# Attention weighing with blocks of a as the stationary operand and v, with two columns of ones, as the moving one

## The chip, the cores and the metric

The kernel runs on all 8 NeuronCores of one Trainium2 chip, each core on its own sequence of 512 tokens by 256 features; the cores exchange nothing. The metric is the device time in microseconds of the slowest core. A run with the hardware profiler gives, besides, the start and end of each instruction on each engine: TensorE (PE, with its weight loads as PEld), VectorE (DVE), ScalarE (ACT), GpSimd (POOL), and SyncE (SP), which starts the transfers.

## What is computed

Two blocks, each with a layer norm, a mixer and an expert network that gates it: `x = x + mixer(xn) * silu(experts(xn))`. The change lies in the first mixer, an attention with a squared score in place of a softmax, 8 key heads with 2 query heads each, 128 features per head, causal:

```python
qk = jnp.einsum('bthd,bshd->bhts', q, k) * scale
a = qk ** DEG                                       # DEG = 2
gate = logG[:, :, :, None] - logG[:, :, None, :]
a = jnp.where(causal, a * jnp.exp(gate), 0.0)
norm = jnp.sum(a, axis=-1) + 1e-06
y = jnp.einsum('bhts,bshd->bthd', a, v)
y = y / jnp.transpose(norm, (0, 2, 1))[..., None]
return y.reshape(B, T, H * R * D) @ Wc + bc
```

## The kernel before

Each product of two float32 matrices is made of three matmuls on operands that were split into a rounded high part and a remainder (`product3`, L113 to L116: high by high, high by low, low by high), all in the 4-byte rounded type. ScalarE writes the high part, VectorE or GpSimd the remainder. `pe.matmul(out, stationary, moving)` loads its stationary operand anew each time.

The work of every engine is an order written out by hand, synchronised by semaphores; there is no scheduler. The stages are layer norm and projections, the attention over the 8 heads `h`, the 34 experts of the first network (`experts0`), then the second block.

In the attention, a pair (h, q), counted `i = 2 h + q`, goes through these steps. `scores` makes the transposed scores in three tiles (keys on the partitions, later queries alone, so 512, 384 and 256 + 128 columns) in two PSUM banks; VectorE multiplies the decay in (`apply_decay`); ScalarE squares twice, once into `a_hi`, once in full (`square`); GpSimd forms `a_lo`. Then the *weighing*: `weigh_high` multiplies `v_hi` and `v_lo` of each block of 128 keys (stationary) by the rows of `a_hi` (moving, 512, 384, 256 and 128 columns) into one bank of `acc_ps`, giving y transposed (features by tokens); `weigh_low` does `v_hi` by `a_lo`; `norm_high` and `norm_low` multiply a matrix of ones by `a_hi` and `a_lo` into `norm_ps`, which gives each token's sum on all partitions. In all 20 matmuls. ScalarE takes Ln and Exp of the sum (`log_norm` L937, `invert` L941), VectorE mends the inverse by a Newton step and applies it (`newton_a` L1348, `newton_b` L1353, `divide` L1358), ScalarE and VectorE split the result (`y_high`, `y_low`), and `output` multiplies it by the output weights.

Beside this, `project(h + 1, k)` makes the next head's two queries and its key in two banks in turn (`proj_ps`), split by `qk_high` (L919) and `qk_low` (L1331). In a round h of TensorE's loop stand: scores of q = 0, the weighing of the head before's second query, `project(h + 1, 1)`, scores of q = 1 with the weighing of q = 0 in pieces between them, `project(h + 1, 2)`, `project(h + 2, 0)`, and from h = 2 on one `output`.

## Time and profile before

| | |
|---|---|
| device time, median of 3 runs (lowest to highest) | 372.7 us (371.55 to 395.89) |
| the profiled execution: device time | 370.83 us |
| its span, slowest core (all cores) | 369.1 us (366.4 to 369.1) |
| TensorE matmul busy, share, instructions | 355.5 us, 96%, 2055 |
| TensorE weight loads busy | 313.7 us, 85%, 2055 |
| VectorE busy | 251.7 us, 68%, 464 |
| ScalarE busy | 236.6 us, 64%, 440 |
| GpSimd busy | 205.2 us, 56%, 187 |

Busy time of TensorE is the union of its matmul records. Matmuls are pipelined, so a record lasts longer than the step to the next matmul's start, and a busy TensorE is not one at its peak. Where steps are told below, they are differences of start times.

### The profile page before, as it was taken

How to read it: one execution, taken by the hardware profiler on the slowest of the kernel's cores; microseconds unless marked ns; L12 is line 12 of the kernel's file. 1: busy time of each engine (PE TensorE's matmuls, PEld its weight loads, DVE VectorE, ACT ScalarE, POOL GpSimd, SP SyncE). 2: the span in 40 equal slices, each digit the busy share in tenths (PEclk: the TensorE clock that was granted, in tenths of full speed). 3: DMA queues.
4: the chain of work that ended last, by engine and by line, in shares of the span. 5: the costliest groups of instructions: out<-in, count | busy, mean ns of one | idle time of the engine just before them, and what ended most of it. 6: DMA issues, size and time to landing. Idle time of an engine off the chain costs nothing.

```text
span 369.1 us, 5888 instructions; the slowest of 8 cores (366.4 to 369.1 us)
## 1 busy us (share of the span) xinstructions
PE 355.5 (96%) x2055; PEld 313.7 (85%) x2055; DVE 251.7 (68%) x464; ACT 236.6 (64%) x440; POOL 205.2 (56%) x187
## 2 busy tenths in 40 slices
PE   7999999999999999999999999999999999999993
PEld 6768888899999999999999889988998768888882
DVE  3494489978697977777675667576557859835443
ACT  2556898888888786747666567564858444645431
POOL 1633757847465666607777788771324555647521
PEclk9999999999999999999999999999999999999998
DMA  6324320311212101183877687964202276565101
GB/s 163 84 106 115 70 75 28 101 71 30 59 30 57 59 0 31 18 216 118 226 203 193 184 194 189 215 165 129 87 1 87 56 260 154 162 141 164 79 0 57
DMA packets 17676, 40.41 MB, mean 109 GB/s; under 512 B 2576, under 2 KB 3568, under 8 KB 17648
## 3 DMA queue, kind: packets, MB, share of 16 engines
q1 hardware_dynamic: 17648, 40.05, 40.6%
q8 instruction: 16, 0.26, 0.3%
q14 instruction: 12, 0.10, 0.1%
HBM read 39.40 MB, written 0.64 MB: 108 GB/s over the span
## 4 chain that ended last, share of the span: by engine, by line
PE 70%; DVE 9%; DMA 7%; ACT 7%; POOL 4%; issue 2%; SPq 1%; DVEq 0%; POOLq 0%; ACTq 0%
PE ring_ps L114 12%; PE ring_ps L115 11%; PE ring_ps L116 11%; PE acc_ps L114 5%; PE acc_ps L116 5%; PE acc_ps L115 5%; DMA w_raw<-in_w_e 3%; PE acc_ps L595 3%; PE one_ps L602 3%; PE acc_ps L578 3%; PE one_ps L586 3%; PE one_ps L114 2%; PE acc_ps L577 2%; PE one_ps L116 2%; PE one_ps L115 2%
## 5 line engine op out<-in xcount | busy, mean ns | idle before, releaser
L1586 POOL TENSOR_TENSOR w_lo<-w_raw,w_hi 128x512 fp32r<-128x512 f32 (+1 forms) x44 | 69.9, 1593 | 40.1 <-ACT w_hi L872 31.3
L114 PE MATMUL ring_ps<-xn_hi,w_hi 128*128 128x512 f32 (+1 forms) x184 | 72.2, 393 | 1.4 <-DVE scratch L1405 0.9
L1607 POOL TENSOR_TENSOR a_lo<-scratch,a_hi 128x512 fp32r<-128x512 f32 (+2 forms) x48 | 55.6, 1178 | 29.2 <-ACT scratch L931 29.2
L115 PE MATMUL ring_ps<-xn_lo,w_hi 128*128 128x512 f32 (+1 forms) x184 | 70.3, 382 | 0.0
L116 PE MATMUL ring_ps<-xn_hi,w_lo 128*128 128x512 f32 (+1 forms) x184 | 70.1, 381 | 0.0
L1618 POOL TENSOR_TENSOR scratch<-scratch 128x512 f32<-128x512 f32 x32 | 44.1, 1379 | 26.2 <-ACT scratch L962 26.1
L872 ACT ACTIVATE w_hi<-w_raw 128x512 fp32r<-128x512 f32 (+1 forms) x58 | 42.1, 729 | 3.7 <-DMA w_raw<-in_w_e 3.3
L114 PEld LDWEIGHTS ring_ps<-xn_hi,w_hi 128*128 128x128 f32 x184 | 34.7, 189 | 7.7 <-DVE scratch L1405 1.3
L116 PEld LDWEIGHTS ring_ps<-xn_hi,w_lo 128*128 128x128 f32 x184 | 34.6, 188 | 7.0
L1341 DVE TENSOR_TENSOR ring_ps<-ring_ps,scratch 128x512 f32<-128x512 f32 (+2 forms) x48 | 28.4, 604 | 17.6 <-PE ring_ps L116 15.0
L115 PEld LDWEIGHTS ring_ps<-xn_lo,w_hi 128*128 128x128 f32 x184 | 34.8, 189 | 4.9 <-issue 0.2
L955 ACT ACTIVATE a_hi<-scratch 128x512 fp32r<-128x512 f32 x20 | 12.7, 633 | 35.6 <-DVE scratch L1405 29.0
L1618 POOL TENSOR_TENSOR scratch<-scratch,v_hi 128x512 f32<-128x512 f32 x15 | 20.2, 1345 | 27.1 <-ACT scratch L979 23.4
L929 ACT ACTIVATE a_hi<-ring_ps 128x512 fp32r<-128x512 f32 (+2 forms) x48 | 25.5, 531 | 7.8 <-DVE ring_ps L1341 7.3
L962 ACT ACTIVATE scratch<-ring_ps 128x512 f32<-128x512 f32 x34 | 20.2, 595 | 14.7 <-PE ring_ps L116 14.7
L1405 DVE TENSOR_TENSOR ring_ps<-scratch,ring_ps 128x512 f32<-128x512 f32 x32 | 22.2, 694 | 9.6 <-POOL scratch L1618 9.4
L114 PE MATMUL acc_ps<-w_hi,a_hi 128*128 128x256 f32 x96 | 27.3, 284 | 0.7 <-DVE a_lo L1378 0.7
L116 PE MATMUL acc_ps<-w_hi,a_lo 128*128 128x256 f32 x96 | 27.2, 283 | 0.0
L115 PE MATMUL acc_ps<-w_lo,a_hi 128*128 128x256 f32 x96 | 27.2, 283 | 0.0
L931 ACT ACTIVATE scratch<-ring_ps 128x512 f32<-128x512 f32 (+2 forms) x48 | 25.7, 535 | 0.0
L1405 DVE TENSOR_TENSOR scratch<-scratch,ring_ps 128x512 f32<-128x512 f32 x15 | 10.3, 685 | 20.6 <-POOL scratch L1618 20.5
L1378 DVE TENSOR_TENSOR a_lo<-ring_ps,a_hi 128x512 fp32r<-128x512 f32 x24 | 16.5, 690 | 9.5 <-ACT a_hi L955 9.0
(274 smaller groups left out, 976.0 us busy)
## 6 DMA issues: line engine op xcount, KB each, us to landing
w_raw<-in_w_e SPq DMA_DIRECT2D x34, 256.0 KB, 4.6
scratch<-gates SPq DMA_DIRECT2D x16, 512.0 KB, 6.2
w_raw<-in_w_e SPq DMA_DIRECT2D x20, 384.0 KB, 3.8
v_hi<-gates SPq DMA_DIRECT2D x8, 512.0 KB, 6.5
w_raw<-in_w_qk SPq DMA_DIRECT2D x8, 384.0 KB, 5.2
wc_raw<-in_w_c SPq DMA_DIRECT2D x8, 256.0 KB, 2.7
scratch<-g_rows SPq DMA_DIRECT2D x7, 256.0 KB, 4.5
w_raw<-in_w_v SPq DMA_DIRECT2D x4, 256.0 KB, 4.2
```

The costliest lines, as they stand in the source:

```text
L114: pe.matmul(out, w_hi, x_hi, start=first, stop=False)
L115: pe.matmul(out, w_hi, x_lo, start=False, stop=False)
L116: return pe.matmul(out, w_lo, x_hi, start=False, stop=last)
L872: act.activation(w_tile(w_hi, p), w_raw[:, p % RAW_SLOTS, 0:width], ACT.Copy).then_inc(w_hi_ready, 1)
L929: act.activation(a_hi[:, there], score, ACT.Square, scale=DH ** -0.5).then_inc(a_hi_ready, 1)
L931: act.activation(att[:, there], score, ACT.Square, scale=DH ** -0.5).then_inc(squared, 1)
L962: act.activation(e_act[:, e % E_SLOTS], ex0.z_bank(e), ACT.Relu).then_inc(ex0.act_ready, 1)
L1341: dve.tensor_tensor(score, score, decay[:, h % 2, at:at + width], ALU.mult).then_inc(decayed, 1)
L1405: dve.tensor_tensor(h_out, act_in, z_in, ALU.mult).then_inc(ex.h_ready, 1)
L1586: pool.tensor_tensor(w_tile(w_lo, p), w_raw[:, p % RAW_SLOTS, 0:width], w_tile(w_hi, p).bitcast(F32), ALU.subtract).then_inc(w_lo_pool, 1)
L1607: pool.tensor_tensor(a_lo[:, at:at + width], att[:, at:at + width], a_hi[:, at:at + width].bitcast(F32), ALU.subtract).then_inc(a_ready, 1)
L1618: pool.tensor_tensor(act_io, act_io, ex.e_gate[:, r % (2 * ex.pairs)], ALU.mult).then_inc(ex.gated, 1)
```

## The change

The two operands of the weighing change places. Each of the ten causal blocks of 128 keys by 128 queries of `a_hi` or `a_lo` becomes a stationary operand, and the block's rows of v move: 128 columns, or 130 for `v_hi`, whose rows have got two columns of ones behind each head's features (`DN`). The products come out token by token (tokens on partitions), with the token's sum in column 128. The first block of tokens goes to `first_ps`, the other three to one bank of `acc_ps`. `norm_high`, `norm_low`, `log_norm`, `invert` and the Newton step go. `scale_y` on VectorE adds the epsilon, takes the reciprocal and scales y into SBUF (`y_tok`); `turn_y` on TensorE transposes it back, four blocks of 128, into the bank `turn_ps`, from where it is split as before. Since `turn_ps` takes a bank of the projections, these have one bank left from the fifth on (`proj_bank`). The order of the projections, of the splits and of the first experts' products is shifted.

```diff
-        v_hi, v_lo = sb("v_hi", [P, TT, HKV * DH], F32R), sb("v_lo", [P, TT, HKV * DH], F32R)
+        v_hi, v_lo = sb("v_hi", [P, TT, HKV * DN], F32R), sb("v_lo", [P, TT, HKV * DH], F32R)
+        norms = sb("norms", [P, REP, TT])
...
-        score_ps, proj_ps = ring_ps[:, 0:2], ring_ps[:, 2:4]
-        norm_ps, out_ps = one_ps[:, 0], one_ps[:, 1]
+        score_ps, turn_ps = ring_ps[:, 0:2], ring_ps[:, 3]
+        first_ps, out_ps = one_ps[:, 0], one_ps[:, 1]
...
+        def proj_bank(turn):
+
+            return ring_ps[:, 2 + turn % 2 if turn < 4 else 2]
+
+        def later_y(q):
+
+            return acc_ps[:, q, 0:(TT - 1) * DN].rearrange("p (t d) -> p t d", d=DN)
+
+        def first_y(q):
+
+            return first_ps[:, q * 2 * DH:q * 2 * DH + DN]
...
-                return ring_ps[:, (e * self.nz + n + 2 * (1 - self.stage)) % 4]
+                return ring_ps[:, (e * self.nz + n) % 4 if self.stage else Z_BANK[e % 4]]
...
-            sp.wait_ge(fixed, 3 * QH)
+            sp.wait_ge(y_turned, QH)
...
                 if k == 0:
                     wait_w(pe, "qk", h)
                     pe.wait_ge(xn_ready, HALVES)
-                after(pe, qk_ready, turn - 1)
+                after(pe, qk_ready, turn - 1 if turn <= 4 else turn)
                 for c in range(KC):
                     at = (c * (REP + 1) + n) * DH
-                    mm = product3(pe, proj_ps[:, turn % 2], w(w_hi, "qk", h, at), w(w_lo, "qk", h, at),
+                    mm = product3(pe, proj_bank(turn), w(w_hi, "qk", h, at), w(w_lo, "qk", h, at),
                                   xn_hi[:, c], xn_lo[:, c], c == 0, c == KC - 1)
                 mm.then_inc(qk_proj, 1)
...
-                after(pe, y_ready, i - 1)
+                after(pe, y_scaled, 2 * (i - 1))
                 for tile in range(NTILE):
                     pe.wait_ge(a_hi_ready, i * NTILE + tile + 1)
                     for j in sorted(TILE_KEYS[0][tile]):
-                        head, at, width = slice(h * DH, (h + 1) * DH), A_AT[q][j], width_of(j)
-                        pe.matmul(acc_ps[:, q, T - width:T], v_hi[:, j, head], a_hi[:, at:at + width], start=j == 0, stop=False)
-                        pe.matmul(acc_ps[:, q, T - width:T], v_lo[:, j, head], a_hi[:, at:at + width], start=False, stop=False)
-
-            def norm_high(h, q):
+                        for t in range(max(j, 1), TT):
+                            at = A_AT[q][j] + (t - j) * P
+                            pe.matmul(later_y(q)[:, t - 1], a_hi[:, at:at + P], v_hi[:, j, h * DN:(h + 1) * DN], start=j + t == 1, stop=False)
+                            pe.matmul(later_y(q)[:, t - 1, 0:DH], a_hi[:, at:at + P], v_lo[:, j, h * DH:(h + 1) * DH],
+                                      start=False, stop=False)
+
+            def weigh_low(h, q):
 
                 i = h * REP + q
-                after(pe, fixed, 3 * (i - 1) + 2)
-                for j in range(TT):
-                    at, width = A_AT[q][j], width_of(j)
-                    pe.matmul(norm_ps[:, T - width:T], ones_r[:, :], a_hi[:, at:at + width], start=j == 0, stop=False)
-
-            def weigh_low(h, q):
-
-                i = h * REP + q
+                at = A_AT[q][0]
+                after(pe, y_scaled, 2 * i)
+                pe.wait_ge(a_ready, i * NTILE + 1)
+                pe.matmul(first_y(q), a_hi[:, at:at + P], v_hi[:, 0, h * DN:(h + 1) * DN], start=True, stop=False)
+                pe.matmul(first_y(q)[:, 0:DH], a_hi[:, at:at + P], v_lo[:, 0, h * DH:(h + 1) * DH], start=False, stop=False)
+                pe.matmul(first_y(q), a_lo[:, at:at + P], v_hi[:, 0, h * DN:(h + 1) * DN], start=False, stop=True)
                 for tile in range(NTILE):
                     pe.wait_ge(a_ready, i * NTILE + tile + 1)
                     for j in sorted(TILE_KEYS[0][tile]):
-                        at, width = A_AT[q][j], width_of(j)
-                        pe.matmul(acc_ps[:, q, T - width:T], v_hi[:, j, h * DH:(h + 1) * DH], a_lo[:, at:at + width],
-                                  start=False, stop=j == TT - 1)
-
-            def norm_low(h, q):
-
-                for j in range(TT):
-                    at, width = A_AT[q][j], width_of(j)
-                    mm = pe.matmul(norm_ps[:, T - width:T], ones_r[:, :], a_lo[:, at:at + width], start=False, stop=j == TT - 1)
-                mm.then_inc(summed, 1)
+                        for t in range(max(j, 1), TT):
+                            at = A_AT[q][j] + (t - j) * P
+                            mm = pe.matmul(later_y(q)[:, t - 1], a_lo[:, at:at + P], v_hi[:, j, h * DN:(h + 1) * DN],
+                                           start=False, stop=j + t == 2 * TT - 2)
+                mm.then_inc(weighed, 1)
+
+            def turn_y(h, q):
+
+                i = h * REP + q
...
+                pe.wait_ge(y_scaled, 2 * i + 2)
+                if i:
+                    pe.wait_ge(y_ready, i)
+                else:
+                    pe.wait_ge(qk_ready, 4)
+                for t in range(TT):
+                    mm = pe.transpose(turn_ps[:, t * P:(t + 1) * P], y_tok[:, i % 2, t * P:(t + 1) * P], ident[:, :])
+                mm.then_inc(y_turned, 1)
...
                     weigh_high(h - 1, 1)
-                    if h in EARLY:
-                        weigh_low(h - 1, 1)
-                        norm_high(h - 1, 1)
-                    else:
-                        norm_high(h - 1, 1)
-                        weigh_low(h - 1, 1)
-                    norm_low(h - 1, 1)
+                    weigh_low(h - 1, 1)
+                    turn_y(h - 1, 0)
...
                     pe.wait_ge(out_added, TURN_AT - 1)
@@ -828,32 +853,32 @@
                 scores(h, 1, 0)
                 weigh_high(h, 0)
...
-                    z_products(ex0, 1)
-                else:
+                if h:
+                    turn_y(h - 1, 1)
+                if not last:
                     project(h + 1, 2)
                 scores(h, 1, 2)
                 weigh_low(h, 0)
+                if h >= 2:
+                    output(h // 2 - 1, h % 2)
                 if h + 2 < HKV:
                     project(h + 2, 0)
-                norm_low(h, 0)
-                if h >= 2:
-                    output(h // 2 - 1, h % 2)
             weigh_high(HKV - 1, 1)
-            norm_high(HKV - 1, 1)
             weigh_low(HKV - 1, 1)
-            norm_low(HKV - 1, 1)
+            turn_y(HKV - 1, 0)
+            z_products(ex0, 1)
+            z_products(ex0, 2)
+            turn_y(HKV - 1, 1)
 
...
+
+            experts0(3, last_output)
...
-                act.wait_ge(fixed, 3 * i + 3)
+                act.wait_ge(y_turned, i + 1)
                 if i >= Y_SLOTS:
                     act.wait_ge(out_ready, KC * ((i - Y_SLOTS) // (2 * REP) + 1))
-                act.activation(y_hi[:, i % Y_SLOTS], acc_ps[:, q], ACT.Copy).then_inc(y_hi_ready, 1)
+                act.activation(y_hi[:, i % Y_SLOTS], turn_ps, ACT.Copy).then_inc(y_hi_ready, 1)
...
                 last = h == HKV - 1
+                if not last:
+                    qk_high(h + 1, 0)
...
-                else:
-                    log_norm(h - 1, 1)
-                    invert(h - 1, 1)
...
+                if h:
+                    y_high(h - 1, 0)
                 square(h, 0, 2)
...
                     qk_high(h + 1, 1)
+                square(h, 1, 0)
...
+                else:
+                    y_high(h - 1, 1)
...
-                log_norm(h, 0)
-                invert(h, 0)
...
-            def newton_a(h, q):
+            def scale_y(h, q):
 
                 i = h * REP + q
-                dve.wait_ge(inv_raw, i + 1)
-                after(dve, fixed, 3 * i)
-                dve.scalar_tensor_tensor(out=norm_ps, in0=norm_ps, scalar=EPS_NORM, in1=inv[:, q], op0=ALU.add, op1=ALU.mult).then_inc(fixed, 1)
-
-            def newton_b(h, q):
-                i = h * REP + q
-                dve.wait_ge(fixed, 3 * i + 1)
-                dve.scalar_tensor_tensor(out=fix, in0=norm_ps, scalar=-2.0, in1=inv[:, q], op0=ALU.add, op1=ALU.mult).then_inc(fixed, 1)
-
-            def divide(h, q):
-                i = h * REP + q
-                dve.wait_ge(fixed, 3 * i + 2)
-                dve.scalar_tensor_tensor(out=acc_ps[:, q], in0=acc_ps[:, q], scalar=-1.0, in1=fix, op0=ALU.mult, op1=ALU.mult).then_inc(fixed, 1)
+                late, first, norm = later_y(q), first_y(q), norms[:, q]
+                dve.wait_ge(weighed, i + 1)
+                dve.tensor_scalar(norm[:, 1:TT], late[:, :, DH], EPS_NORM, None, ALU.add).then_inc(inv_steps, 1)
+                dve.tensor_scalar(norm[:, 0:1], first[:, DH:DH + 1], EPS_NORM, None, ALU.add).then_inc(inv_steps, 1)
+                dve.wait_ge(inv_steps, 3 * i + 2)
+                dve.reciprocal(norm, norm).then_inc(inv_steps, 1)
+                dve.wait_ge(inv_steps, 3 * i + 3)
+                after(dve, y_turned, i - 1)
+                dve.tensor_tensor(y_tok[:, i % 2, P:T].rearrange("p (t d) -> p t d", d=DH), late[:, :, 0:DH],
+                                  norm[:, 1:TT].unsqueeze(2).to_broadcast([P, TT - 1, DH]), ALU.mult).then_inc(y_scaled, 1)
+                dve.tensor_scalar(y_tok[:, i % 2, 0:P], first[:, 0:DH], norm[:, 0:1], None, ALU.mult).then_inc(y_scaled, 1)
...
-                dve.tensor_tensor(y_lo[:, i % Y_SLOTS], acc_ps[:, q], y_hi[:, i % Y_SLOTS].bitcast(F32), ALU.subtract).then_inc(y_ready, 1)
+                dve.tensor_tensor(y_lo[:, i % Y_SLOTS], turn_ps, y_hi[:, i % Y_SLOTS].bitcast(F32), ALU.subtract).then_inc(y_ready, 1)
...
+                if not last:
+                    qk_low(h + 1, 0)
+                apply_decay(h, 0, 0)
                 apply_decay(h, 0, 1)
...
                 if h:
-                    newton_a(h - 1, 1)
+                    y_low(h - 1, 0)
+                    scale_y(h - 1, 1)
                 if h == 0:
                     v_low(1, [3])
+                if not last:
+                    qk_low(h + 1, 1)
                 apply_decay(h, 1, 0)
-                if h:
-                    newton_b(h - 1, 1)
-                if not last:
-                    qk_low(h + 1, 0)
-                if h:
-                    divide(h - 1, 1)
                 if last:
                     copy_gates(0)
                 apply_decay(h, 1, 1)
-                if not last:
-                    qk_low(h + 1, 1)
                 if h:
                     split_wc(h - 1)
+                    y_low(h - 1, 1)
                 apply_decay(h, 1, 2)
-                if h:
-                    y_low(h - 1, 1)
                 if not last:
                     qk_low(h + 1, 2)
                 if h in ROUTE:
                     ROUTE[h]()
-                if h + 1 in EARLY:
-                    apply_decay(h + 1, 0, 0)
-                newton_a(h, 0)
-                newton_b(h, 0)
-                divide(h, 0)
+                scale_y(h, 0)
...
+            scale_y(HKV - 1, 1)
             y_low(HKV - 1, 0)
             add_output(HKV // 2 - 2, 1)
             split_wc(HKV - 1)
-            newton_a(HKV - 1, 1)
-            newton_b(HKV - 1, 1)
-            divide(HKV - 1, 1)
```

(The rest follows from this: the split of v writes around the ones, SyncE waits for `y_turned` instead of the last `fixed` before it goes on with the gates, the gates' tiles have one more dimension, and a memset of 64 ones in `v_hi` takes the place of one of 128 columns.)

On TensorE, in round 4, this is what stood at the weighing of the head before's second query, from the 256-wide key block to the end of `weigh_low` (out <- moving, stationary; `norm_low` follows with four more):

```order
L577 MATMUL acc_ps<-a_hi,v_hi 128x256
L578 MATMUL acc_ps<-a_hi,v_lo 128x256
L577 MATMUL acc_ps<-a_hi,v_hi 128x128
L578 MATMUL acc_ps<-a_hi,v_lo 128x128
L586 MATMUL one_ps<-a_hi,ones_r 128x512
L586 MATMUL one_ps<-a_hi,ones_r 128x384
L586 MATMUL one_ps<-a_hi,ones_r 128x256
L586 MATMUL one_ps<-a_hi,ones_r 128x128
L595 MATMUL acc_ps<-a_lo,v_hi 128x512
L595 MATMUL acc_ps<-a_lo,v_hi 128x384
L595 MATMUL acc_ps<-a_lo,v_hi 128x256
L595 MATMUL acc_ps<-a_lo,v_hi 128x128
```

In the changed kernel, at the same place, the last of nine pairs of `weigh_high`, then `weigh_low`, `turn_y` of the first query and the next scores:

```order
L601 MATMUL acc_ps<-v_hi,a_hi 128x130
L602 MATMUL acc_ps<-v_lo,a_hi 128x128
L611 MATMUL one_ps<-v_hi,a_hi 128x130
L612 MATMUL one_ps<-v_lo,a_hi 128x128
L613 MATMUL one_ps<-v_hi,a_lo 128x130
L619 MATMUL acc_ps<-v_hi,a_lo 128x130 x9
L632 MATMUL ring_ps<-ident,scratch 128x128 x4
L114 MATMUL ring_ps<-qk_hi 128x2x128
L115 MATMUL ring_ps<-qk_lo,qk_hi 128x2x128
L116 MATMUL ring_ps<-qk_hi,qk_lo 128x2x128
```

Twenty matmuls of falling width became thirty of 130 or 128 columns and four transposes, one behind another, up to the scores behind them.

On VectorE, in round 4, from the split of y of the head before's first query (each row with the semaphores that it waits for):

```order
L1363 TENSOR_TENSOR y_lo<-acc_ps,y_hi 128x512 [waits y_hi_ready]
L1341 TENSOR_TENSOR ring_ps<-ring_ps,scratch 128x512 [waits scored]
L1348 SCALAR_TENSOR_TENSOR one_ps<-one_ps,scratch 128x512 [waits fixed,inv_raw]
L1341 TENSOR_TENSOR ring_ps<-ring_ps,scratch 128x512 [waits scored]
L1353 SCALAR_TENSOR_TENSOR scratch<-one_ps,scratch 128x512 [waits fixed]
L1331 TENSOR_TENSOR qk_lo<-ring_ps,qk_hi 128x512 [waits qk_hi_ready]
L1358 SCALAR_TENSOR_TENSOR acc_ps<-acc_ps,scratch 128x512 [waits fixed]
L1341 TENSOR_TENSOR ring_ps<-ring_ps,scratch 128x384 [waits scored]
L1331 TENSOR_TENSOR qk_lo<-ring_ps,qk_hi 128x512 [waits qk_hi_ready]
```

And in the changed kernel, from the same split:

```order
L1368 TENSOR_TENSOR y_lo<-ring_ps,y_hi 128x512 [waits y_hi_ready]
L1355 TENSOR_SCALAR norms<-acc_ps 128x3 [waits weighed]
L1356 TENSOR_SCALAR norms<-one_ps 128x1
L1358 RECIPROCAL norms<-norms 128x4 [waits inv_steps]
L1361 TENSOR_TENSOR scratch<-acc_ps,norms 128x384 [waits y_turned,inv_steps]
L1363 TENSOR_SCALAR scratch<-one_ps,norms 128x128
L1338 TENSOR_TENSOR qk_lo<-ring_ps,qk_hi 128x512 [waits qk_hi_ready]
L1348 TENSOR_TENSOR ring_ps<-ring_ps,scratch 128x512 [waits scored]
L1348 TENSOR_TENSOR ring_ps<-ring_ps,scratch 128x384 [waits scored]
```

The three passes of 512 columns that stood between the decays are now one block of five smaller instructions behind `y_low`, and the split of a projection stands behind that block, ahead of the decay of the second query's first tile.

## Rows read from the trace of the kernel before

**Rows 1.** Stretches view over the attention heads, all engines.

```profile
core 0: us, PE busy (x) PEld busy (x) DVE busy (x) ACT busy (x) POOL busy (x), PEclk, DMA share, GB/s
38.00:161.30 123.30, 122.97 (x745) 112.11 (x743) 99.27 (x184) 99.41 (x202) 75.33 (x83) 1.00 0.22 55
```

**Rows 2.** Waits of TensorE, same stretch (total us, times, longest).

```profile
PE ring_ps L114 <- DVE qk_lo L1331: 0.3, 1, 0.3
```

**Rows 3.** Time line of TensorE (start, length in us): last weighing's start and end.

```profile
158.16 0.40 PE L577 MATMUL acc_ps<-a_hi,v_hi 128*128 128x512 f32 x1
...
161.29 0.44 PE L114 MATMUL ring_ps<-xn_hi,w_hi 128*128 128x512 f32 x1
161.57 0.39 PE L115 MATMUL ring_ps<-xn_lo,w_hi 128*128 128x512 f32 x1
161.80 0.40 PE L116 MATMUL ring_ps<-xn_hi,w_lo 128*128 128x512 f32 x1
```

**Rows 4.** Time line of TensorE: narrow matmuls at the end of a weigh_high.

```profile
150.79 0.28 PE L578 MATMUL acc_ps<-a_hi,v_lo 128*128 128x256 f32 x1
150.91 0.23 PE L577 MATMUL acc_ps<-a_hi,v_hi 128*128 128x128 f32 x1
150.97 0.27 PE L578 MATMUL acc_ps<-a_hi,v_lo 128*128 128x128 f32 x1
151.08 0.39 PE L114 MATMUL ring_ps<-qk_hi 128*128 128x384 f32 x1
151.31 0.34 PE L115 MATMUL ring_ps<-qk_lo,qk_hi 128*128 128x384 f32 x1
151.48 0.34 PE L116 MATMUL ring_ps<-qk_hi,qk_lo 128*128 128x384 f32 x1
```

**Rows 5.** Time line of the weight loads, same place.

```profile
150.91 0.19 PEld L578 LDWEIGHTS acc_ps<-a_hi,v_lo 128*128 128x128 f32 x1
151.02 0.19 PEld L114 LDWEIGHTS ring_ps<-qk_hi 128*128 128x128 f32 x1
151.13 0.19 PEld L115 LDWEIGHTS ring_ps<-qk_lo,qk_hi 128*128 128x128 f32 x1
```

**Rows 6.** Time line of TensorE: the second router's matmuls, and those behind.

```profile
269.31 0.96 PE L513 MATMUL acc_ps<-rw,scratch 128*128 128x16 f32 x8
270.13 0.36 PE L114 MATMUL ring_ps<-xn_hi,w_hi 128*128 128x256 f32 x1
270.33 0.28 PE L115 MATMUL ring_ps<-xn_lo,w_hi 128*128 128x256 f32 x1
```

**Rows 7.** Time line of TensorE: eight transposes, and the matmuls behind.

```profile
326.81 1.04 PE L503 MATMUL one_ps<-ident,x 128*128 128x128 f32 x8
327.61 0.48 PE L114 MATMUL ring_ps<-xn_hi,w_hi 128*128 128x512 f32 x1
327.93 0.39 PE L115 MATMUL ring_ps<-xn_lo,w_hi 128*128 128x512 f32 x1
```

**Rows 8.** Groups by line and shape, VectorE, attention heads.

```profile
line engine op names shapes xcount | busy us, mean ns | idle before us <-releasers
L1331 DVE TENSOR_TENSOR qk_lo<-ring_ps,qk_hi 128x512 fp32r<-128x512 f32 x21 | 14.3, 681 | 1.5 <-ACT qk_hi L919 1.4
L1358 DVE SCALAR_TENSOR_TENSOR acc_ps<-acc_ps,scratch 128x512 f32<-128x512 f32 x15 | 10.4, 695 | 0.3
L1341 DVE TENSOR_TENSOR ring_ps<-ring_ps,scratch 128x384 f32<-128x384 f32 x15 | 8.3, 556 | 0.0
L1280 DVE RECIPROCAL rt_stat<-rt_stat 128x4 f32<-128x4 f32 x1 | 0.2, 178 | 0.0
```

**Rows 9.** The same for ScalarE.

```profile
L919 ACT ACTIVATE qk_hi<-ring_ps 128x512 fp32r<-128x512 f32 x21 | 12.9, 614 | 0.4
L937 ACT ACTIVATE scratch<-one_ps,eps_norm 128x512 f32<-128x512 f32 x15 | 10.4, 693 | 9.4 <-PE one_ps L602 9.4
L941 ACT ACTIVATE scratch<-scratch 128x512 f32<-128x512 f32 x15 | 9.5, 633 | 0.5
```

More of the change, by code:

```diff
@@ L642, in z_products @@
             def z_products(ex, e):
[L644 removed]
+                if ex.stage == 0 and e == 1:
                     pe.wait_ge(squared, QH * NTILE)
@@ L1330, in qk_low @@
                 dve.wait_ge(qk_hi_ready, turn + 1)
-                dve.tensor_tensor(qk_lo[there], proj_ps[:, turn % 2], qk_hi[there].bitcast(F32), ALU.subtract).then_inc(qk_ready, 1)
+                dve.tensor_tensor(qk_lo[there], proj_bank(turn), qk_hi[there].bitcast(F32), ALU.subtract).then_inc(qk_ready, 1)
             def apply_decay(h, q, tile):
```

90 lines of the change are left out of this document (35 added, 55 removed).

## Prediction

> **What bounds the kernel now.** I read first the stretches view over the attention heads, from 38.0 us (the second weighing) to 161.3 us (the end of the last), then the view of waits for the same stretch. TensorE is busy for 122.97 of 123.30 us at a granted clock of 1.00, VectorE and ScalarE for 99 us each, GpSimd for 75 us [rows 1]. The waits view holds a single wait of TensorE, 0.3 us [rows 2]. So the stage is TensorE's own stream from end to end. Work taken off VectorE or ScalarE here shortens nothing by itself, and what counts is how long TensorE takes from the start of one matmul to the start of the next. Durations do not tell that, since a matmul's record runs on under the next ones; the time line of TensorE does, by its starts.
>
> The time line shows two rules. Where matmuls are wide, the step from start to start follows the columns: 0.23 us for 512 [rows 3], 0.17 us for 384, 0.12 us for 256 [rows 4]. Where they are 128 wide it does not go on falling. The pair of 128-wide matmuls at 150.91 and 150.97 steps 0.06 us and then 0.11 us [rows 4]. The weight loads say why: every matmul has one, also where it has the same stationary operand as the one ahead, and the loads for this pair and for the next matmuls start at 150.91, 151.02 and 151.13, 0.11 us apart [rows 5]. A narrow matmul ahead of a wide one hides one load; after that the load of 128 columns of 4-byte weights, 0.11 us, is the step. The clearest row is the router's: eight matmuls of only 16 columns run from 269.31 to 270.13, and the 256-wide matmul behind them still steps 0.20 us instead of 0.12 us [rows 6]. With that debt the eight cost 0.82 + 0.08 = 0.90 us, 0.112 us each, for 16 columns. Eight transposes of 128 columns give (0.80 + 0.32 - 0.23) / 8 = 0.111 us [rows 7]. So 0.112 us is the floor of a matmul with a fresh 128x128 stationary of 4-byte values, whatever moves.
>
> **The change part by part.** *Removed from TensorE.* A weighing is 20 matmuls today: eight in weigh_high, four each in norm_high, weigh_low, norm_low, of 512, 384, 256 and 128 columns. The last one stands in one piece: it starts at 158.16, the matmul behind it at 161.29, and that one steps 0.28 us where 0.23 us is usual [rows 3]. With this debt it costs 3.13 + 0.05 = 3.18 us. There are 16 (8 heads by 2 queries): 50.9 us. The 0.3 us wait of rows 2 is not part of it.
>
> *Added to TensorE.* A weighing becomes 30 matmuls of 130 or 128 columns: 18 in weigh_high, 12 in weigh_low, each with a block of a as its stationary. They stand in unbroken runs, 30 plus the four of turn_y for a head's second query (first order rows), 18, 12 and 4 for its first. Their columns alone would take 0.06 us each, the step of the 128-wide matmul whose load was hidden [rows 4]; their loads take 0.112 us. A run of 30 has no wide matmul to hide loads behind, so I take the load: 480 x 0.112 = 53.8 us. The bounds are 0.06 and 0.115 us, the latter the pair of rows 4 with its debt, (0.17 + 0.23 - 0.17) / 2. Turning y back is four transposes per weighing, in the same form as rows 7: 64 x 0.112 = 7.2 us, all on TensorE's stream. Together 61.0 us, against 50.9 us: +10.1 us.
>
> *VectorE and ScalarE.* Per weighing ScalarE loses Ln and Exp, 693 + 633 ns; VectorE loses three passes of 695 ns and gets two adds and a reciprocal of a few columns (about 0.18 us each, as the 4-column reciprocal) and two scalings of 384 and 128 columns, the first near the 556 ns of a 384-wide product out of PSUM, the second some 0.23 us [rows 8, 9]. That is about 1.3 us for 2.1 us. Both engines were below 81% busy and TensorE did not wait for them [rows 1, 2], so I count nothing. What hides the chain of scale_y is TensorE's own work: turn_y of the second query comes after scores, a projection and an 18-matmul run.
>
> *One bank instead of two for the projections.* From the fifth projection on each waits for the split of the one just ahead (proj_bank, and qk_ready up to turn instead of turn - 1), since turn_ps takes the other bank. The split is ScalarE's 614 ns and VectorE's 681 ns [rows 8, 9]. In the tight place, project(h+1, 2), TensorE has since project(h+1, 1) scores of 512 (0.7 us), 18 weighing matmuls (2.0 us), scores of 384 (0.5 us) and four transposes (0.45 us): 3.6 us. On VectorE the split queues behind y_low and scale_y (second order rows), 0.7 + 1.3 us, most of it while the projection itself runs (6 x 0.23 = 1.4 us). That leaves over 1 us to spare. For heads 0 and 1 there is no output between, so project(h+2, 0) comes 12 x 0.112 = 1.3 us after scores that the split also has to await: 0.61 + 0.68 us plus 0.42 us of queue, a stall of about 0.3 us each. I take +0.5 us in all; bounds 0 and one whole split, 1.3 us, in each of 7 heads, 9 us.
>
> *The rest at nothing.* The first expert's products move behind the last weighing, where z_products of 1 and 2 (2 x 1.4 us) stand between weighed and turn_y(7, 1) and hide scale_y and y_low; without that cover it would be about 2 us, once. Gate loads that awaited the last divide now await the last transpose, some 2 us later; the weights that those experts need are loaded ahead. The memset of 64 columns for the ones instead of 128 is ahead of the first token's arrival. v in rows of 130 changes no count of elements.
>
> **The sum.** 370.83 us (the profiled execution; span 369.1) + 10.1 + 0.5 = 381.4 us. That execution lies 1.9 us below the median of the runs shown, 372.7, and 0.7 below the lowest of them, so the median of the changed kernel should lie a little above its own sum: I say 382 us, 2.5% over 372.7.
>
> **Rivals.** *A: the loads hide.* Were a run of 130-wide matmuls fed at the step of their columns, 0.06 us, as the first of the pair in rows 4, 480 would take 28.8 us, with the transposes 36.0 us: 14.9 us saved, 356.4 us by the sum and 357 us for the median. For it: the columns moved fall from 6,400 to 3,880 per weighing. Against it: the second of the pair already paid 0.11 us, and so did each of the 16-wide ones.
>
> *B: half of the loads hide.* The pair of rows 4 takes 0.17 us for two, 0.086 us each, without its debt. If runs went at that rate, 480 x 0.086 = 41.3, with the transposes 48.5 us against 50.9 us: -2.4 + 0.5, 369 us, no change. For it: it is the only 4-byte rounded pair of this width here, and no longer run of that form is in the trace. Against it: the debt that the matmul behind the pair pays, 0.06 us [rows 4]. The point from which it decides is 0.090 us per matmul; below it the change does not lose.
>
> The Trainium skill, TensorE: Matmul & The Clock Gate, section Back-to-back issue gap, gives for a sustained stream of loads and matmuls about 81 ns per matmul of 128 columns. By it the 480 would be 38.9 us and the kernel some 5 us faster than before, about 366 us; rows 6 and 7, at 0.112 and 0.111 us, do not agree, though they move other operands.
>
> *C: a new wait on top.* The split of a projection comes late in the heads, because VectorE holds it behind scale_y, which waits for weighed, and y_low, which waits for the transposes. Half exposed it costs 0.65 us in 7 heads, 4.6 us: 387 us; wholly, 391 us. For it: two engines hand over twice more per weighing than before. Against it: over 1 us to spare in the count above, and VectorE and ScalarE carry less.
>
> **How the numbers follow.** The forecast (load-bound, few waits) 0.70, A 0.07, B with what lies between it and A 0.10, C 0.13. The forecast's own range is 378 to 384 (0.107 to 0.115 us per matmul; 0 to 1.3 us of stalls). The range 375 to 389 takes in the forecast, the upper edge of B and most of C, and leaves about 2 in 10 out. About 2% is what a measurement of this kernel can tell from no change, 7.5 us here. Faster by more: A alone, 0.07. Within 2%: B and the lower part of the forecast, 0.26. Slower by more: 0.67.
>
> **What would show it.** Right: in the weighing runs TensorE's starts 0.11 us apart and its loads without a gap; a head longer by about 1.3 us with no wait in it; VectorE and ScalarE less busy in the stage; four transposes in 0.45 us. Wrong: starts 0.06 us apart (A), about 0.085 us (B), or waits of TensorE for qk_lo, the scaled y or y_lo of more than 0.3 us per head (C). Where steps are 0.11 us and the kernel is still not slower, the removed matmuls were dearer than their starts say.

## The result and the profile after

| | before | after |
|---|---|---|
| device time, median (lowest to highest) | 372.7 us (371.55 to 395.89) | 382.8 us (382.36 to 383.66) |
| ratio, 95% interval | | 1.0285 [1.0257, 1.0312] |
| the profiled execution; span, slowest core | 370.83; 369.1 us | 383.38; 381.7 us |
| spans of all cores | 366.4 to 369.1 us | 377.1 to 381.7 us |

The kernel became 2.85% slower, 10.6 us by the ratio, where the prediction said 382 us and a range of 375 to 389. The ratio leaves out slow executions, such as the one of 395.89 us, so it is not quite that of the two medians.

Part 1 of the page of the changed kernel:

```profile
PE 365.5 (96%) x2279; PEld 324.9 (85%) x2279; DVE 236.2 (62%) x496; ACT 218.7 (57%) x408; POOL 202.9 (53%) x186
```

TensorE has 224 matmuls more and is 10 us busier; VectorE and ScalarE are 15 and 18 us less busy, and nothing came of that. The stretches view over the heads, the answer to [rows 1], and the waits of TensorE in the same stretch, the answer to [rows 2]:

```profile
core 0: us, PE busy (x) PEld busy (x) DVE busy (x) ACT busy (x) POOL busy (x), PEclk, DMA share, GB/s
37.00:172.60 135.60, 133.97 (x974) 125.38 (x974) 86.23 (x219) 82.56 (x173) 74.63 (x83) 1.00 0.22 53
```

```profile
engine line waited for: us in total, times, longest us
PE ring_ps L114 <- DVE qk_lo L1338: 1.5, 3, 0.8
PE ring_ps L114 <- ACT scratch L956: 0.2, 1, 0.2
```

TensorE is still the stream that sets the stage, and its weight loads are now busy in 125.4 of 135.6 us where they were in 112.1 of 123.3. What a weighing has become shows in the time line of TensorE (start, length): a whole one of a second query, with the scores ahead of it and behind it.

```profile
151.32 0.34 PE L116 MATMUL ring_ps<-qk_hi,qk_lo 128*128 128x384 f32 x1
151.50 0.23 PE L601 MATMUL acc_ps<-v_hi,a_hi 128*128 128x130 f32 x1
151.56 0.27 PE L602 MATMUL acc_ps<-v_lo,a_hi 128*128 128x128 f32 x1
151.67 0.27 PE L601 MATMUL acc_ps<-v_hi,a_hi 128*128 128x130 f32 x1
151.78 0.28 PE L602 MATMUL acc_ps<-v_lo,a_hi 128*128 128x128 f32 x1
...
153.79 1.17 PE L619 MATMUL acc_ps<-v_hi,a_lo 128*128 128x130 f32 x9
154.80 0.62 PE L632 MATMUL ring_ps<-ident,scratch 128*128 128x128 f32 x4
155.17 0.36 PE L114 MATMUL ring_ps<-qk_hi 128*128 128x256 f32 x1
155.38 0.28 PE L115 MATMUL ring_ps<-qk_lo,qk_hi 128*128 128x256 f32 x1
```

The first matmul steps 0.06 us, because its successor's load was hidden behind the 384-wide one; from the second on the starts lie 0.11 us apart, and nine of L619 take 154.80 - 153.79 = 1.01 us. The weighing with its transposes lasts from 151.50 to 155.17, 3.67 us, and the 256-wide matmul behind it steps 0.21 us instead of 0.12: 3.76 us in all, the four transposes included. For the weighing of [rows 3] the prediction worked out 3.18 us. The loads in another weighing of this form stand 0.11 us apart without a gap:

```profile
165.64 0.19 PEld L602 LDWEIGHTS acc_ps<-v_lo,a_hi 128*128 128x128 f32 x1
165.75 0.19 PEld L601 LDWEIGHTS acc_ps<-v_hi,a_hi 128*128 128x128 f32 x1
165.86 0.19 PEld L602 LDWEIGHTS acc_ps<-v_lo,a_hi 128*128 128x128 f32 x1
```

Over all 480 weighing matmuls the median step is 0.112 us with 130 columns and 0.111 us with 128. On VectorE the new work is (groups by line and shape, mean ns of one behind the comma):

```profile
L1361 DVE TENSOR_TENSOR scratch<-acc_ps,norms 128x384 f32<-128x384 f32 x16 | 8.9, 557 | 0.5
L1363 DVE TENSOR_SCALAR scratch<-one_ps,norms 128x128 f32<-128x128 f32 x16 | 5.5, 341 | 0.0
L1358 DVE RECIPROCAL norms<-norms 128x4 f32<-128x4 f32 x16 | 2.8, 178 | 0.5
L1355 DVE TENSOR_SCALAR norms<-acc_ps 128x3 f32<-128x3 f32 x16 | 2.5, 153 | 4.2 <-PE acc_ps L619 4.1
```

Behind the heads, from the start of the last weighing or transposing matmul to TensorE's end, it takes 201.0 to 202.9 us on the eight cores before, where one expert's products (1.4 us) are in it that stand in the heads after, and 199.3 to 203.1 us after. With the same work the mean is 0.6 us longer, which the spread of the cores covers.

At the very end something systematic did change. From TensorE's end to the end of the span it is 5.2 to 5.7 us on the eight cores before and 6.0 to 6.2 us after, 0.6 us more on the mean. The last transfer of the output lands 2.0 to 2.4 us after its issue begins, and 2.8 to 2.9 us after the change. While it runs, an instruction load of 8 KB is under way on every core of the changed kernel and of the seven made from it below, and on no core of the kernel before and the three made from it. That this load is the cause was not tested.

### The profile page after: what moved, and what is told of

Read it like the earlier page. It is cut to its first block, busy times and chain, and to the rows that moved or that the text cites. A ratio compares the mean times of both kernels' runs of the same rounds, so it can differ in the third digit from the quotient of the medians.

```text
span 381.7 us, 6355 instructions; the slowest of 8 cores (377.1 to 381.7 us)
## 1 busy us (share of the span) xinstructions
PE 365.5 (96%) x2279; PEld 324.9 (85%) x2279; DVE 236.2 (62%) x496; ACT 218.7 (57%) x408; POOL 202.9 (53%) x186
## 4 chain that ended last, share of the span: by engine, by line
PE 64%; DVE 11%; ACT 8%; DMA 7%; POOL 4%; issue 3%; SPq 1%; DVEq 0%; POOLq 0%; ACTq 0%
PE ring_ps L114 10%; PE ring_ps L115 10%; PE ring_ps L116 10%; PE acc_ps L114 4%; PE acc_ps L116 4%; PE acc_ps L115 4%; DMA w_raw<-in_w_e 4%; PE acc_ps L619 4%; PE acc_ps L602 4%; PE acc_ps L601 4%; POOL scratch L1610 3%; PE one_ps L114 2%; PE one_ps L115 2%; PE one_ps L116 2%; DMA v_hi<-gates 2%
## 5 line engine op out<-in xcount | busy, mean ns | idle before, releaser
L1610 POOL TENSOR_TENSOR scratch<-scratch 128x512 f32<-128x512 f32 x32 | 42.9, 1340 | 29.8 <-ACT scratch L977 29.6
L602 PE MATMUL acc_ps<-v_lo,a_hi 128*128 128x128 f32 x144 | 33.0, 274 | 0.0
L601 PE MATMUL acc_ps<-v_hi,a_hi 128*128 128x130 f32 x144 | 32.2, 270 | 0.0
L602 PEld LDWEIGHTS acc_ps<-v_lo,a_hi 128*128 128x128 f32 x144 | 27.6, 192 | 0.3
L601 PEld LDWEIGHTS acc_ps<-v_hi,a_hi 128*128 128x128 f32 x144 | 27.6, 191 | 0.3
```

Of the source, the lines that this page charges most:

```text
L601: pe.matmul(later_y(q)[:, t - 1], a_hi[:, at:at + P], v_hi[:, j, h * DN:(h + 1) * DN], start=j + t == 1, stop=False)
L602: pe.matmul(later_y(q)[:, t - 1, 0:DH], a_hi[:, at:at + P], v_lo[:, j, h * DH:(h + 1) * DH], start=False, stop=False)
L1610: pool.tensor_tensor(act_io, act_io, ex.e_gate[:, r // 2 % ex.pairs, r % 2], ALU.mult).then_inc(ex.gated, 1)
```

## The experiments

Ten kernels ran, each timed against the kernel before on the same chip. "Heads" is the time from the start of the first weighing matmul to the start of the last weighing or transposing one, lowest to highest of the eight cores. In the changed kernel and what is made from it this stretch holds one expert's products more (1.4 us), so it is compared within a family.

| kernel | made from | median us | ratio to before, 95% interval | heads, us |
|---|---|---|---|---|
| before | | 372.7 | | 123.5 to 124.5 |
| after | | 382.8 | 1.0285 [1.0257, 1.0312] | 135.7 to 135.8 |
| half_cols | after | 387.3 | 1.0443 [1.0397, 1.0489] | 138.9 to 142.0 |
| interleave | after | 385.3 | 1.0385 [1.0348, 1.0423] | 138.6 to 140.4 |
| two_byte | after | 369.0 | 0.9948 [0.9931, 0.9966] | 120.5 to 122.3 |
| low_two_byte | after | 371.2 | 1.0011 [0.9995, 1.0026] | 124.1 to 125.7 |
| turn_one | after | 380.8 | 1.0270 [1.0228, 1.0312] | 130.9 to 131.0 |
| two_banks | after | 381.75 | 1.0293 [1.0253, 1.0332] | 135.2 to 135.3 |
| low_two_banks | after | 370.1 | 0.9985 [0.9966, 1.0005] | 123.0 to 123.9 |
| short_inverse | before | 369.8 | 0.9974 [0.9959, 0.9989] | 123.0 to 124.4 |
| norm_less | before | 367.1 | 0.9895 [0.9865, 0.9924] | 117.1 to 118.1 |
| fold | before | 383.4 | 1.0329 [1.0267, 1.0391] | 132.8 to 132.9 |

The kernel before had medians of 370.7 to 370.9 us beside the ten and 372.7 us beside the changed one, so the ratios are what is compared; 1% is 3.7 us.

### Half of the moving columns

```diff
-  pe.matmul(later_y(q)[:, t - 1], a_hi[:, at:at + P], v_hi[:, j, h * DN:(h + 1) * DN], start=j + t == 1, stop=False)
+  pe.matmul(later_y(q)[:, t - 1, DH // 2:DN], a_hi[:, at:at + P], v_hi[:, j, h * DN + DH // 2:(h + 1) * DN], start=j + t == 1, stop=False)
```

(and the other five matmuls of the weighing alike)

> The changed kernel, but the narrow weighing matmuls move 66 and 64 columns instead of 130 and 128 (the upper half of a head's features and the two columns of ones; the lower half of its features is left out of y). The number of matmuls and their stationary blocks stay. Theory (a narrow step lasts as long as the load of the next block, 0.111 us, and the moving columns hide beside it): the step stays at 0.11 us and the time at 382.8 us, give or take 1. Rival (the columns count): 480 x 64 / 2.4 GHz = 12.8 us less, 370 us, with steps of 0.085 us.

The step did not move: median 0.112 us with 66 columns and 0.112 us with 64. So the columns are not what a step is made of at this width. The time did not stay, though: 1.0443 against 1.0285. The stretches view of core 0 and its time line show why:

```profile
118.00:120.00 2.00, 2.00 (x21) 2.00 (x20) 1.13 (x3) 2.00 (x6) 1.38 (x5) 1.00 0.11 42
120.00:124.00 4.00, 4.00 (x20) 3.76 (x20) 1.01 (x2) 1.89 (x4) 1.99 (x2) 0.57 0.32 110
124.00:134.00 10.00, 10.00 (x76) 9.45 (x75) 8.14 (x23) 5.63 (x12) 6.12 (x5) 1.00 0.22 48
```

```profile
119.44 1.30 PE L619 MATMUL acc_ps<-v_hi,a_lo 128*128 128x66 f32 x9
120.56 1.11 PE L632 MATMUL ring_ps<-ident,scratch 128*128 128x128 f32 x4
121.32 0.56 PE L114 MATMUL ring_ps<-qk_hi 128*128 128x256 f32 x1
...
122.75 0.63 PE L114 MATMUL ring_ps<-xn_hi,w_hi 128*128 128x512 f32 x1
123.18 0.63 PE L115 MATMUL ring_ps<-xn_lo,w_hi 128*128 128x512 f32 x1
```

The granted clock falls at the end of a run of 30 narrow matmuls (117.18 to 120.56), with TensorE busy throughout and no wait in it. 512 columns then step 0.43 us (122.75 to 123.18), which is the lower level, 1.2 GHz. It falls again at 171 us, behind the last weighing. On this core the heads are 3.2 us longer with the two dips, and the waits of TensorE are those of the changed kernel; on others, which dip at other places too, it is up to 6.2 us. In the changed kernel, where 130 and 128 columns move in the same run, the clock is 1.00 there.

### Narrow matmuls between wide ones

```diff
-  weigh_low(h - 1, 1)
+  weigh_low(h - 1, 1, () if last else project_apart(h + 1, 1))
```

(`project_apart` hands over the six 512-wide matmuls of the projection, and `weigh_low` puts one behind each of its first six in `acc_ps`)

> The changed kernel, but in six of the heads the six 512-column projection matmuls for the next head stand between the narrow low weighing matmuls, one after the other, instead of together behind the scores. Theory (a step is the longer of a matmul's own columns and the load of the one load that stands behind it in line; a wide matmul hides one load, as it did before): no gain, 382.8 us give or take 1; the steps of the wide matmuls stay at 0.22 us and those of the narrow ones between them at 0.11. Rival (a wide matmul lets the loads run ahead, so that narrow ones beside it take their 0.056 us of columns): 6 heads x 6 x 2 x 0.056 = 4 us less, 379 us.

Time line of TensorE, head 1:

```profile
48.73 0.22 PE L636 MATMUL acc_ps<-v_hi,a_lo 128*128 128x130 f32 x1
48.79 0.45 PE L580 MATMUL ring_ps<-xn_lo,w_hi 128*128 128x512 f32 x1
49.08 0.22 PE L636 MATMUL acc_ps<-v_hi,a_lo 128*128 128x130 f32 x1
49.14 0.44 PE L580 MATMUL ring_ps<-xn_hi,w_lo 128*128 128x512 f32 x1
49.42 0.22 PE L636 MATMUL acc_ps<-v_hi,a_lo 128*128 128x130 f32 x1
```

The sum of a pair is what the theory said: 49.08 - 48.73 = 0.35 us, and 0.23 + 0.11 = 0.34 us apart. The split within it is not: the narrow one steps 0.06 us and the wide one 0.28 to 0.29, since a load begins with the matmul ahead of it (the wide one's at 49.08, beside the narrow matmul that starts there), and a narrow matmul ahead covers 0.06 us of a load's 0.11. In this pair a wide matmul covers one load, and the loads do not run ahead. No gain, then. The kernel even got 1% slower than the changed one: on core 0 the heads are 2.8 us longer, of which 1.2 us are the wait for qk_lo in head 1, 1.63 us now where it was 0.42. The other 1.6 us were not traced to one cause. On five cores the heads are 140.1 to 140.4 us, against 138.6 on this and two others, and on exactly these five the granted clock falls behind that wait: 0.89 over 60 to 75 us, where the three have 1.00. The slowest cores are among the five, so some 1.6 us of the loss go with the clock.

### 2-byte operands

```diff
+  def short(there):
+      return there.bitcast(BF16).rearrange("p (n two) -> p n two", two=2)[:, :, 1]
...
-  pe.matmul(later_y(q)[:, t - 1], a_hi[:, at:at + P], v_hi[:, j, h * DN:(h + 1) * DN], start=j + t == 1, stop=False)
+  pe.matmul(later_y(q)[:, t - 1], short(a_hi[:, at:at + P]), short(v_hi[:, j, h * DN:(h + 1) * DN]), start=j + t == 1, stop=False)
```

(and the other five matmuls of the weighing alike)

> The changed kernel, but the weighing matmuls read both operands as 2-byte numbers (the upper halves of the 4-byte ones, in place, at a stride of 4 bytes): y is weighed with less precision, the count of matmuls, rows and columns stays. Theory one (the load's 0.11 us belongs to a stationary block of 4-byte numbers): the narrow step falls towards its columns, 0.06 us, and the time by up to 480 x 0.05 = 24 us, to some 359 us. Theory two (128 rows of stationary cost 0.11 us whatever their bytes): step and time stay, 382.8 us give or take 1.

Time line of TensorE and of the weight loads in it:

```profile
46.98 0.22 PE L607 MATMUL acc_ps<-v_lo,a_hi 128*128 128x128 bf16 x1
47.03 0.22 PE L606 MATMUL acc_ps<-v_hi,a_hi 128*128 128x130 bf16 x1
47.10 0.22 PE L607 MATMUL acc_ps<-v_lo,a_hi 128*128 128x128 bf16 x1
```

```profile
46.98 0.10 PEld L606 LDWEIGHTS acc_ps<-v_hi,a_hi 128*128 128x128 bf16 x1
47.04 0.10 PEld L607 LDWEIGHTS acc_ps<-v_lo,a_hi 128*128 128x128 bf16 x1
47.10 0.10 PEld L606 LDWEIGHTS acc_ps<-v_hi,a_hi 128*128 128x128 bf16 x1
```

Theory one stands. The step is 0.06 us (median 0.060 and 0.059), which is that of the columns, and a load's record is 0.10 us long where the 4-byte one is 0.19. The moving operand got 2-byte values too, but half_cols halved what moves and the step stayed. So the 0.11 us belongs to a block of 4-byte values. The Trainium skill, TensorE: Matmul & The Clock Gate, section Weight-path perf modes, says the same: a block of 128 columns loads about twice as fast where its type is not a 4-byte float.

Of the 24 us that the steps gave, the kernel kept 13.8 us by the medians, 12.5 us by the ratios. The waits of TensorE in the heads say where the rest went:

```profile
PE ring_ps L115 <- DVE qk_lo L1343: 4.6, 3, 2.1
PE one_ps L115 <- issue: 2.4, 4, 1.0
```

With a shorter stream the splits of the projections come late in heads 0 and 1. Behind the longest of these waits, 2.1 us, the clock falls on five of the eight cores (0.84 over 55 to 66 us; 1.00 on the other three). The turned-round weighing is now 0.5% faster than the kernel before, but with y weighed to the precision of 2-byte values.

The same with 2-byte operands in the low terms alone, so that the high term stays as it was:

> The changed kernel, but only the low terms of the weighing (the weights with v's low parts, the low parts of the weights with v) read both operands as 2-byte numbers; the high term stays 4-byte, so what is rounded away lies some 2^8 below the low parts. Theory (a matmul's step is its own columns or the load of the matmul BEHIND it, whichever is longer, and a 2-byte block loads faster): a high matmul, with a 2-byte block behind it, falls to 0.06 us; a low one with a 4-byte block behind it stays at 0.11 in the high part of the weighing and falls to 0.06 in the low part; 2 x 144 x 0.05 = 14 us off TensorE's stream, of which two_byte kept 13.8 of 24: 8 to 12 us, time 371 to 375. Rival (the load of a matmul's own block sets its step): the high steps stay at 0.11 us and those with v's low parts fall, same sum.

Ratio 1.0011: as fast as the kernel before, and 2.7% or 10 us faster than the changed one, as both theory and rival had it. Time line of TensorE:

```profile
77.30 0.31 PE L606 MATMUL acc_ps<-v_hi,a_hi 128*128 128x130 f32 x1
77.44 0.24 PE L607 MATMUL acc_ps<-v_lo,a_hi 128*128 128x128 bf16 x1
77.49 0.31 PE L606 MATMUL acc_ps<-v_hi,a_hi 128*128 128x130 f32 x1
```

The steps are neither's: by the medians a high matmul steps 0.147 us and the low one behind it 0.041, together 0.188 us where 0.06 + 0.11 = 0.17 us was expected. The split is nearer the rival's: the long step is that of the matmul with the 4-byte block of its own. With two banks kept longer:

> low_two_byte with the two banks of PSUM kept two turns longer, as in two_banks. Theory (the waits of heads 0 and 1 are VectorE's and ScalarE's pace): 0 to 0.7 us off low_two_byte. Rival (with a faster TensorE the single bank becomes the wait): 1.5 us or more off.

0.9985 [0.9966, 1.0005] against 1.0011 [0.9995, 1.0026], 1.0 us, and the heads 1.1 to 1.8 us shorter. That is between the two, nearer to the theory; it does not separate from the kernel before.

### One transpose of four

```diff
-  for t in range(TT):
+  for t in range(1):
       mm = pe.transpose(turn_ps[:, t * P:(t + 1) * P], y_tok[:, i % 2, t * P:(t + 1) * P], ident[:, :])
```

> The changed kernel, but of the four transposes of a head's scaled y one is made (three quarters of y are not turned). Theory (TensorE's stream is the bound, each transpose 0.11 us of it): 48 x 0.11 = 5.3 us less, 377.5 us. Rival (the transposes lie in time in which TensorE would wait anyway): no change, 382.8 us give or take 1.

The heads got 4.75 us shorter on every core (131.0 against 135.7), close to the 5.3. So the theory holds for the stage, and its 377.5 us did not come: the ratio fell by 0.15% only, and the intervals overlap. The gain is given back behind the heads on some of the cores, and the slowest counts: spans run from 372.9 to 378.7 us. Waits of GpSimd from 270 to 320 us, core 3 (372.9 us) first, then core 7 (378.7 us):

```profile
POOL scratch L1610 <- DMA v_hi<-gates: 2.8, 1, 2.8
...
POOL scratch L1610 <- DMA v_hi<-gates: 5.4, 1, 5.4
```

The second network's gates are fetched through memory, and on core 7 GpSimd waits 2.6 us longer for them; TensorE there waits 2.5 us for VectorE's product with them, and on core 3 not at all. The kernel before has this wait too (3.8 us of GpSimd on its core 0), so it is no part of the change, but what is saved ahead of it is not all seen at the end.

### Two banks for the projections two turns longer

```diff
-  return ring_ps[:, 2 + turn % 2 if turn < 4 else 2]
+  return ring_ps[:, 2 + turn % 2 if turn < 6 else 2]
```

(and the waits of the projections and of the first transpose to match)

> The changed kernel, but the projections of heads 0 and 1 keep two banks of PSUM two turns longer (the first transpose waits for them), so that the projection at 39.6 us needn't wait for the subtract of the one before it. Theory (the single bank is the cause of the waits there): the waits of 0.75 us at 39.6 us and 0.3 us at 43.6 us go, and the first-to-last-weighing stretch gets 1.0 to 1.4 us shorter, time 381.5 us. Rival (VectorE and ScalarE set the pace of head 0): the time lost there moves to the next wait for the squares, 0 to 0.4 us off.

The waits of TensorE from 30 to 62 us stand in brackets in the time line; the changed kernel, and then this one:

```profile
40.21 0.50 PE L114 MATMUL ring_ps<-xn_hi,w_hi 128*128 128x512 f32 x1 [0.77 <-DVE qk_lo L1338]
42.02 0.36 PE L114 MATMUL ring_ps<-qk_hi 128*128 128x256 f32 x1 [0.16 <-ACT scratch L956]
44.20 0.47 PE L114 MATMUL ring_ps<-xn_hi,w_hi 128*128 128x512 f32 x1 [0.29 <-DVE qk_lo L1338]
59.99 0.47 PE L114 MATMUL ring_ps<-xn_hi,w_hi 128*128 128x512 f32 x1 [0.42 <-DVE qk_lo L1338]
```

```profile
41.48 0.36 PE L114 MATMUL ring_ps<-qk_hi 128*128 128x256 f32 x1 [1.19 <-ACT scratch L956]
58.99 0.47 PE L114 MATMUL ring_ps<-xn_hi,w_hi 128*128 128x512 f32 x1 [0.43 <-DVE qk_lo L1338]
```

Two of the waits for qk_lo went, and 1.0 us of them came back as a wait for the squares that free the score bank: 1.6 us of waits in both kernels. The heads are 0.5 us shorter all the same, with two stops of TensorE fewer; the time is the same. So of what head 0 loses the single bank is worth about 0.5 us, nearer to the rival than to the theory; the rest is the pace of VectorE and ScalarE there. norm_less (below), with two banks throughout and a faster TensorE, meets such a wait for the squares too, 1.1 us in head 1.

### Relief of VectorE and ScalarE alone, and of TensorE alone

```diff
-  act.activation(inv[:, q], norm_ps, ACT.Ln, bias=eps_norm[:, :]).then_inc(logged, 1)
+  act.activation(inv[:, q, 0:P], norm_ps[:, 0:P], ACT.Ln, bias=eps_norm[:, :]).then_inc(logged, 1)
```

(Exp and the Newton steps alike; the division uses the 128 columns for all four blocks)

> The kernel before, but logarithm, exponential and the two Newton steps of each weighing work on 128 of 512 columns, and the division uses these 128 for all four blocks of tokens (the norms of the other three blocks are left out). It gives VectorE and ScalarE about the relief that the change gives them (some 2 x 0.4 us and 2 x 0.45 us a head) and leaves TensorE's stream as it is. Theory (TensorE is the bound, the other two only follow): 372.7 us less 0 to 1. Rival (their load holds TensorE up somewhere in the heads): 3 us or more off.

0.9974 [0.9959, 0.9989]: 1.0 us. VectorE fell from 251.7 to 238.3 busy us and ScalarE from 236.6 to 227.8; 22 us of work on the two engines is worth 1 us.

```diff
   def norm_low(h, q):
...
-      for j in range(TT):
+      for j in range(TT - 1, TT):
```

> The kernel before, but the low part of the sum of weights is one matmul of 128 columns instead of four of 512, 384, 256 and 128 (the low parts of the other three key blocks are left out). Theory (TensorE's stream sets the pace one for one): 16 x (0.23 + 0.17 + 0.12) = 8.3 us off, the stretch from the first to the last weighing 8.3 us shorter, time 364.4. Rival (behind TensorE's 122.97 busy us of 123.30 the next engine is close): a part of it comes back as waits of PE for VectorE or ScalarE, half or less is gained.

The heads got 6.2 us shorter on the mean of the cores (123.8 to 117.6), of the 8.3 us taken away. Its new waits of TensorE there:

```profile
PE ring_ps L114 <- ACT scratch L931: 1.1, 1, 1.1
PE one_ps L586 <- DVE scratch L1353: 0.4, 1, 0.4
```

They are 1.5 of the 2.1 us that did not come out. Both stand early (48.2 us, in the round of head 1, and 61.3 us, in that of head 2); from there on the stream is TensorE's again but for one stop of 0.3 us. So TensorE is the bound, with the next engines close behind only in the first rounds. The time fell 1.05%, 3.9 us: as in turn_one, a part is given back behind the heads on the slowest core.

### A sum of weights with fewer matmuls

```diff
-  pe.matmul(norm_ps[:, T - width:T], ones_r[:, :], a_hi[:, at:at + width], start=j == 0, stop=False)
...
-  mm = pe.matmul(norm_ps[:, T - width:T], ones_r[:, :], a_lo[:, at:at + width], start=False, stop=j == TT - 1)
...
+  pool.tensor_tensor(att[:, j2 + P:j2 + 2 * P], att[:, j2 + P:j2 + 2 * P], att[:, j3:j3 + P], ALU.add).then_inc(folded, 1)
...
+  pool.tensor_tensor(att[:, j1 + P:j1 + 3 * P], att[:, j1 + P:j1 + 3 * P], att[:, j2:j2 + 2 * P], ALU.add).then_inc(folded, 1)
...
+  for j in range(2):
...
+      mm = pe.matmul(norm_ps[:, T - width:T], ones[:, :], att[:, at:at + width], start=j == 0, stop=j == 1)
```

> The kernel before, but the sum of weights is no longer made of eight matmuls of fp32r parts: GpSimd adds key blocks 3 and 2 into block 1 (two additions of 128 and 256 columns), and two plain float32 matmuls of 512 and 384 columns sum over the keys. Estimate: a plain float32 matmul takes twice the columns (0.46 and 0.34 us), so a weighing's sum is 0.80 instead of 1.27 us. Theory: 16 x 0.47 = 7.5 us off, 365 us. Rival (GpSimd, 75.3 of 123.3 us busy before, gets 16 x 1.15 us more, and its additions come late): PE waits for them, 0 to 3 us off or slower.

It is 3.3% slower, with the heads 9.0 us longer, and neither theory nor rival had the main cause of it; the waits for GpSimd are the smaller part. Time line of TensorE:

```profile
109.21 1.67 PE L597 MATMUL one_ps<-scratch,ones 128*128 128x512 f32 x4
110.42 0.58 PE L114 MATMUL one_ps<-wc_hi,y_hi 128*128 128x256 f32 x1
110.83 0.28 PE L115 MATMUL one_ps<-wc_lo,y_hi 128*128 128x256 f32 x1
```

The two matmuls are recorded as four, last 1.21 us, and leave a debt of 0.29 us (0.41 where 0.12 is usual): 1.50 us for 896 columns, 1.67 ns each, which is four times 1 / 2.4 GHz and not twice. My estimate of 0.80 us, for which no trace had a row, was half of it, and the eight matmuls that it replaces took 1.27. The Trainium skill, FP8 and Floating Point Precision, section TensorE Precision Notes, has four passes for a true 4-byte float, and the time of this run fits that. That alone is 16 x 0.23 = 3.7 us; waits of TensorE for qk_lo (2.4 us) and for the additions (1.9 us) come on top, which leaves about 1 us without a name.

## Why the prediction was right, and where not

**The load is the floor of a narrow matmul.** Right. 0.112 us was taken from eight router matmuls of 16 columns and eight transposes; 480 matmuls of 130 and 128 columns step 0.112 and 0.111 us. half_cols shows that columns don't count at this width and two_byte that the load does. Rivals A and B are out, and with them the 81 ns of the Trainium skill's section Back-to-back issue gap (TensorE: Matmul & The Clock Gate): for 4-byte blocks the step here is 0.111 us, and the measurement decides. The pair of [rows 4] was rightly read as one hidden load and one paid.

**The sum of the weighing.** Right in kind, a tenth too high. Summed over all sixteen weighings on core 0, each run with the debt on the matmul behind it, it is 51.7 us before and 60.6 us after, +9.0 us, where the text had 50.9, 61.0 and +10.1. The added side was nearly right. The removed side was sized by the last weighing alone, 3.18 us, and the sixteen took 3.23 us on the mean. Most of the loss is turning y back: 64 transposes at 0.11 us are some 7 us of it, and the 480 narrow matmuls cost only about 2 us more than the 320 wide ones that they replace. turn_one bears that out: 48 transposes less made the heads 4.75 us shorter.

**VectorE and ScalarE at nothing.** Right to 1 us for the kernel before (short_inverse); in the changed one the stalls of head 0, below, are in part their pace. scale_y takes 153 + 147 + 178 + 557 + 341 ns, 1.38 us, where about 1.3 was estimated; the 128-column scaling was underestimated, 341 for 230 ns.

**The single bank, +0.5 us.** This is the step that missed, in one of its places and in its size. The two stalls that it named, project(h+2, 0) of heads 0 and 1, are there with 0.29 and 0.42 us (its own terms, 0.61 + 0.68 + 0.42 - 1.3, give 0.4 us each and not 0.3). But it said that project(h+1, 2) had over 1 us to spare, and in head 0 this waits 0.77 us: there is no transpose ahead of it in that head, and norm_high no longer stands there. The waits view has 1.7 us instead of the 0.3 us of [rows 2], +1.4 us. two_banks shows that the bank is the reason for some 0.5 us of the loss, and that VectorE and ScalarE would hold TensorE up in head 0 for the rest anyway. Rival C did not come: from head 2 on no wait of TensorE is left in the heads.

**The sum.** From the first weighing to the end of the last, with the same work in both (the second expert's products, 1.4 us, and the last transposes, 0.4 us, added to the stretch after), it is 123.56 us before (37.73 to 161.29) and 132.56 + 1.8 = 134.3 us after (36.75 to 169.31): +10.8 us, of which 9.0 and 1.4 us are named. The other 0.4 us lie about the waits, where the matmul behind one steps 0.34 us (the one at 40.21) and not 0.23. Predicted were 10.6 us, from a weighing 1.1 us too dear and stalls 0.9 us too cheap, or 1.3 us with the slow steps about them. The misses cancelled, and so far the nearness of the number is luck.

**The rest at nothing.** The moved expert products and the gates' loads cost nothing that stands out of the spread of the cores. The 0.6 us behind TensorE's end were not foreseen.

## What to carry to other kernels

Count a matmul as the longer of its moving columns and the load of its stationary block; swapping the operands so that many small blocks are loaded turns a column-bound stream into a load-bound one. Here 3,880 columns in 30 loads were no faster than 6,400 in 20, and the four transposes that turn the result back came on top. Before such a swap, look at the element size: with 2-byte blocks the load hid behind 128 columns (a step of 0.06 us in place of 0.11), and only then did the fewer columns pay. And an engine that only follows the bound can be relieved for nothing: 22 us off VectorE and ScalarE were worth 1 us.
